# A Mamba and mixture-of-experts block: the FFN residual moves from four GpSimd passes to products with the unit matrix on TensorE

### Which function is being tuned?

```python
# x: (8, 1024, 256) f32; DM = 256, DI = 512, 16 states, 8 experts of which 2 are chosen
xn = layernorm(x)
h  = mamba(xn)                                # in_proj, conv of 4 taps, selective scan, out_proj
h  = ln(h + xn) * ln1_w + ln1_b               # h1
f  = leaky(h @ ffn_w1.T + ffn_b1)             # 256 -> 512
f  = f @ ffn_w2.T + ffn_b2                    # 512 -> 256
attn = ln(f + h) * ln2_w + ln2_b              # the residual f + h is what the change moves
out = x + attn + moe(xn)
```

### Which lines change?

For each block of 128 tokens, the four products of the second FFN layer leave their accumulation open, and two products with the unit matrix add the transposed h1T into the same PSUM tile, 128 columns each. h1T holds the scaled and shifted values already. The four GpSimd passes, their set-up addition and their semaphore are gone. VectorE's addition now takes the PSUM tile and the bias ffn_b2, spread over the partitions, in place of h1 and the PSUM tile. The write of the next h1T waits for the second FFN product of the chunk before in place of the first.

```diff
-        ln1_s = sb("ln1_s", [P, 3, DM])
+        fb2_s = sb("fb2_s", [P, DM])
@@ TensorE, attn(c), second FFN layer
                     for m in range(F):
                         t = pe.matmul(post_bank(c, j - j % 2)[:, j % 2 * DM:(j % 2 + 1) * DM], fT[:, m, j * P:(j + 1) * P],
-                                      f2_s[:, m, :], start=(m == 0), stop=(m == F - 1))
+                                      f2_s[:, m, :], start=(m == 0), stop=False)
+                    for k in range(K):
+                        t = pe.matmul(post_bank(c, j - j % 2)[:, j % 2 * DM + k * P:j % 2 * DM + (k + 1) * P], h1T[:, k, j * P:(j + 1) * P],
+                                      ident[:, :], start=False, stop=(k == K - 1))
                     if j % 2:
                         t.then_inc(s_f2mm, 1)
@@ VectorE, attn(c)
                     w.wait_ge(s_f2mm, 2 * c + r + 1)
-                    w.wait_ge(s_aff, 6 * c + 4)
                     w.wait_ge(s_h1tr, K * (c + 1))
-                    dve.tensor_tensor(h1[:, 2 * r:2 * r + 2, :], h1[:, 2 * r:2 * r + 2, :],
-                                      post_bank(c, 2 * r)[:, :].rearrange("p (j d) -> p j d", j=2), ALU.add).then_inc(s_hres, 1)
+                    w.wait_ge(s_hn, 2 * c + 1)
+                    w.wait_ge(s_wrest, N_WREST)
+                    dve.tensor_tensor(h1[:, 2 * r:2 * r + 2, :], post_bank(c, 2 * r)[:, :].rearrange("p (j d) -> p j d", j=2),
+                                      fb2_s[:, :].unsqueeze(1).to_broadcast([P, 2, DM]), ALU.add).then_inc(s_hres, 1)
@@ ScalarE, attn(c), write of h1T
-                    w.wait_ge(s_f1mm, F * c)
+                    w.wait_ge(s_f2mm, 2 * c)
@@ GpSimd, attn(c)
-                for r in range(2):
-                    yield at + 37 + r
-                    w.wait_ge(s_h1tr, K * (c + 1))
-                    w.wait_ge(s_b1, 1)
-                    pool.tensor_tensor(h1[:, 2 * r:2 * r + 2, :], h1[:, 2 * r:2 * r + 2, :],
-                                       ln1_s[:, 0:1, :].to_broadcast([P, 2, DM]), ALU.mult).then_inc(s_aff, 1)
-                for r in range(2):
-                    yield at + 36 + r
-                    w.wait_ge(s_aff, 6 * c + r + 1)
-                    pool.tensor_tensor(h1[:, 2 * r:2 * r + 2, :], h1[:, 2 * r:2 * r + 2, :],
-                                       ln1_s[:, 1:2, :].to_broadcast([P, 2, DM]), ALU.add).then_inc(s_aff, 1)
```

More of the change, by code:

```diff
@@ L39, in go, with build_block @@
             self.due = next(self.pieces, NEVER)
-def build_block(nc: bass.Bass, x, win, wconv, bconv, wx, wdt, alog, dvec, wout, ln1, ln1_rows, f1, fb1, f2,
+def build_block(nc: bass.Bass, x, win, wconv, bconv, wx, wdt, alog, dvec, wout, fb2, ln1_rows, f1, fb1, f2,
                 ln2, ln2_b, m1, mb1, m2, mb2, cent, wroute, ident_in, identb_in, sel_in, out):
@@ L161, in build_block @@
         N_MS = 4
-        s_b1 = sem("b1")
         s_bu, s_dA, s_scan, s_carry, s_hT, s_sum = (
@@ L279, in rest @@
                 for dst, src in ((mb1_s[:, :], mb1), (mb2_s[0:E, :], mb2),
-                                 (wout_s[:, :, :], wout), (ln1_s[:, :, :], ln1), (f1_s[:, :, :], f1), (fb1_s[:, :], fb1),
+                                 (wout_s[:, :, :], wout), (fb2_s[:, :], fb2), (f1_s[:, :, :], f1), (fb1_s[:, :], fb1),
                                  (f2_s[:, :, :], f2), (ln1_col[:, :, :], ln1_rows), (ln2_s[:, :], ln2),
@@ L958, in setup @@
                 pool.tensor_tensor(css[:, 0:1], css[:, 1:2], mhalf[0:E, 0:1], ALU.pow).then_inc(s_csp, 1)
[L960 to L964, removed]
             def pre(c):
@@ L1036, in attn @@
                     yield at + 60 + r
-                    w.wait_ge(s_aff, 6 * c + 5 + (0 if c == NC - 1 else r))
+                    w.wait_ge(s_aff, 2 * c + 1 + (0 if c == NC - 1 else r))
                     w.wait_ge(s_fin, 2 * c + r + 1)
@@ L1082, in moe @@
                                    ALU.subtract).then_inc(s_gsp, 1)
-            weave(FIRST, [Stream(setup()), Stream(offset())] + [Stream(f(c)) for c in range(NC) for f in (attn, moe, pre)], main)
+            weave(FIRST, [Stream(setup())] + [Stream(f(c)) for c in range(NC) for f in (attn, moe, pre)], main)
 def kernel(**inputs):
@@ L1116 @@
         "wout": rows(a[A + "out_proj_w"].T),
-        "ln1": every(a[A + "ln1_w"], a[A + "ln1_b"], a[A + "ffn_b2"]),
+        "fb2": every(a[A + "ffn_b2"])[:, 0, :],
         "ln1_rows": np.stack([rows(a[A + "ln1_w"]), rows(a[A + "ln1_b"])], 1),
```

### Where does the old version spend its time?

The page is one execution under the profiler, slowest core; times in us unless marked ns, Lnnn a source line. Parts: engine busy times, 40 slices in busy tenths (PEclk is TensorE's granted clock), DMA queues, the critical chain, the costliest instruction groups (busy, mean ns, idle before and its releaser), DMA issues.

```text
span 2391.2 us, 28868 instructions
## 1 busy us (share of the span) xinstructions
PE 2060.2 (86%) x9410; PEld 1327.3 (56%) x9410; DVE 2238.6 (94%) x3005; ACT 1501.7 (63%) x2183; POOL 1680.8 (70%) x1413
## 2 busy tenths in 40 slices
PE   6789897988989799897988989799898988989786
PEld 3356464654647456464655647456464654646554
DVE  4899999999999999999999999999999999999992
ACT  5656757657576666757667576666757657576641
POOL 3567686776867677686776867687686776878662
PEclk8879899999989999899998989999998998989898
DMA  4111111121111111111121111111111121111100
GB/s 144 45 32 40 45 47 46 41 66 41 52 42 54 48 41 58 48 48 43 41 67 41 54 41 53 49 41 58 49 48 41 41 67 41 52 42 49 44 28 13
DMA packets 85162, 116.05 MB, mean 49 GB/s; under 512 B 8898, under 2 KB 51283, under 8 KB 84884
## 3 DMA queue, kind: packets, MB, share of 16 engines
q1 hardware_dynamic: 85012, 114.21, 15.5%
HBM read 105.27 MB, written 8.91 MB: 48 GB/s over the span
## 4 chain that ended last, share of the span: by engine, by line
DVE 38%; PE 25%; POOL 16%; issue 15%; ACT 5%; DVEq 0%; SPq 0%; DMA 0%; POOLq 0%; ACTq 0%
DVE hrows L567 19%; DVE y L579 11%; POOL bu L928 9%; PE hT L330 5%; PE moe_ps L543 5%; PE side_ps L486 3%; PE side_ps L431 3%; PE side_ps L495 3%; DVE hid L729 2%; PE pre_ps L372 2%; DVE pre_ps L642 2%; POOL y L1016 2%; PE pre_ps L390 2%; POOL hres L1033 1%; ACT pre_ps L785 1%
## 5 line engine op out<-in xcount | busy, mean ns | idle before, releaser
L928 POOL TENSOR_TENSOR bu<-xs,bbc 128x1024 f32<-128x1024 f32 x512 | 1204.6, 2356 | 366.2 <-DVE hrows L567 316.3
L749 ACT ACTIVATE dA_ps<-dt,alog_s 128x512 f32<-128x512 f32 x1008 | 688.8, 688 | 717.5 <-DVE hrows L567 713.3
L330 PE MATMUL hT<-ident,hrows 128*128 128x128 f32 x4096 | 647.5, 291 | 202.1 <-DVE y L579 201.0
L579 DVE SCALAR_TENSOR_TENSOR y<-hT,cT,y 128x512 f32<-128x512 f32 x1024 | 745.5, 728 | 55.4 <-PE hT L330 52.8
L330 PEld LDWEIGHTS hT<-ident,hrows 128*128 128x128 f32 x4096 | 498.6, 148 | 508.6 <-DVE y L579 268.2
L567 DVE TENSOR_TENSOR_SCAN hrows<-dA_ps,carry,bu 128x512 f32<-128x512 f32 x504 | 641.3, 1272 | 0.0
L567 DVE TENSOR_TENSOR_SCAN hrows<-dA_ps,bu 128x512 f32<-128x512 f32 x504 | 610.7, 1212 | 3.4 <-ACT dA_ps L749 1.6
L510 PE MATMUL moe_ps<-xnT,m1w 128*128 128x512 f32 x512 | 244.9, 601 | 22.7 <-ACT hid L898 22.7
L543 PE MATMUL moe_ps<-m2w,hid 128*128 128x256 f32 x1024 | 247.7, 388 | 0.0
L543 PEld LDWEIGHTS moe_ps<-m2w,hid 128*128 128x128 f32 x1024 | 186.7, 191 | 42.3 <-issue 21.2
L372 PE MATMUL pre_ps<-xnT,win_s 128*128 128x512 f32 x244 | 141.3, 709 | 17.1 <-DVE glog L621 16.3
(11 more groups left out here) (185 smaller groups left out, 2423.7 us busy)
## 6 DMA issues: line engine op xcount, KB each, us to landing
bbc<-b_rows SPq DMA_DIRECT2D x256, 256.0 KB, 3.2
m1w<-in_m SPq DMA_DIRECT2D x128, 128.0 KB, 2.0
xn<-in_x SPq DMA_DIRECT2D x16, 512.0 KB, 4.9
xres<-in_x SPq DMA_DIRECT2D x16, 512.0 KB, 5.3
out_y<-hres SPq DMA_DIRECT2D x15, 512.0 KB, 4.3
win_s<-in_win SPq DMA_DIRECT2D x1, 1024.0 KB
f_s<-in_f SPq DMA_DIRECT2D x2, 512.0 KB
m2w<-in_m SPq DMA_DIRECT2D x8, 128.0 KB, 5.8
```

The lines of the kernel that those rows point to most:

```text
L330: t = pe.transpose(hT[i % NHT][:, g * P:(g + 1) * P], hrows[:, (q * G + g) % NH, j * P:(j + 1) * P], ident[:, :])
L579: dve.scalar_tensor_tensor(out=y[c % 2][:, j, :], in0=hT[i % NHT][:, :], scalar=cT[c % 2][:, j, n:n + 1], in1=y[c % 2][:, j, :], op0=ALU.m ...
L749: act.activation(dA_tile(s), dt[c % 2][:, g, :], ACT.Exp, scale=nega[:, g, n:n + 1]).then_inc(s_dA, 1)
L928: pool.tensor_tensor(bu[i % NBU][:, :, :], xs[c % 2][:, 2 * half:2 * half + 2, :], bbc[q % NBB][:, :].unsqueeze(1).to_broadcast([P, 2, T]) ...
```

### How long did it take before?

| what | number |
|---|---|
| time of the profiled execution | 2392.94 us |
| its span | 2391.2 us |
| VectorE busy | 2238.6 us (94%) |
| TensorE busy | 2060.2 us (86%) |
| GpSimd busy | 1680.8 us (70%) |
| ScalarE busy | 1501.7 us (63%) |
| VectorE idle ahead of the scans L567 | 0.0 and 3.4 us (two forms) |
| VectorE idle ahead of L579, ended by TensorE's L330 | 52.8 us, 92 times, longest 3.3 us |
| GpSimd idle ahead of L928, ended by VectorE's scan | 316.3 us, 210 times |

### What was predicted before the run?

VectorE, busy 94% of the span, was taken to bound the kernel. 2392.8 us plus 9 us for the woven chunks and 2.3 us at the end gave 2404 us, range 2392 to 2414.

### What happened to the run time?

New time over old: 1.0113, so slower.

The changed kernel took 2419.21 us (median of four, 2416.66 to 2419.84) beside 2391.56 us for the kernel before (median of four, 2389.79 to 2394.11); the ratio is 1.0113, 95% interval 1.0095 to 1.013. Measured once more beside the kernel before it was 1.0091 (1.0077 to 1.0104). I had forecast 2404 us, at most 2414.

The account below looks back on a forecast made before the run.

Parts of the forecast that it names:

- freeing GpSimd shortens nothing: GpSimd, all chunks: some 81 us of passes leave an engine already waiting 316.3 us for scans, so no time is gained.
- The first pair of blocks is split over two slots, and I count nothing for it: First pair of token blocks in each chunk: the added products there were given no cost.
- Other chunks will have more slack, so I take two thirds: 15 woven chunks, second pair: 13 us if all paid in full, cut to two thirds, 9 us.
- the price read from one chunk, 0.9 us: Second pair of a middle chunk: 1.16 less 0.28, about 0.9 us of new VectorE waiting per chunk.
- 1.16 us for the products: TensorE, two token blocks: eight added instructions of 128 columns, priced from the same-shaped D-skip products, take 1.16 us.
- 0.28 us of slack ahead of the multiply-add into y: Middle chunk, second pair: a transpose ends 0.28 us before the scan ahead of its reader is over.
- The end: Last chunk: VectorE waits directly for the second FFN product, so all four blocks' additions show, 2 x 1.16 = 2.3 us.

### Why was the prediction wrong?

**The main cause.** TensorE works in order, and the products with the unit matrix (0.61 us for each block of 128 tokens) stand ahead of things that VectorE, the busiest engine, needs next. The FFN of a chunk runs between the scans of the next one, its four blocks in two pairs. In the profiled run of the change VectorE loses 0.5 to 0.7 us around the first pair in each of 14 chunks, around the second pair 0.9 us (1.4 in the last), and at the end of the kernel 1.6 us: 8.0 + 13.9 + 1.6 = 23.5 us, against a measured growth of 27.6 us between the medians and 23.7 us between the profiled runs. Every one of six traces with both halves of the products shows 22.9 to 23.5 us there, with GpSimd's passes or without; with the products for one pair alone only that pair's share is there; without the products it is 0.3 us and the kernel took 0.9991 times the time before. That matmuls do not overtake one another is also what the Trainium skill says, page "TensorE: Matmul & The Clock Gate", section "The mechanism"; the trace agrees: in chunk 9 the four small transposes that VectorE waits for start at 1475.33 us, behind the last of the products, which start at 1474.79.

**That freeing GpSimd shortens nothing was right.** Its wait for the scans grew from 316.3 to 406.3 us, and with the passes gone and the products left out the time did not change (0.9973 to 1.0009).

**"The first pair of blocks is split over two slots, and I count nothing for it" was the step that failed.** The work there has too little slack. Behind the pair's second block, the gate products that VectorE multiplies into hid start 0.89 us later than before (5.79 us after the pair's first product in place of 4.90, in chunk 5), VectorE's waits for gate products go from 11 to 25, and the pair costs 8.0 us in all. With the products for this pair alone it cost 7.3 us.

**"Other chunks will have more slack, so I take two thirds" failed too.** The price was paid in every one of the 15 chunks, 0.89 to 0.91 us in 14 of them and 1.4 in the last: 13.9 us instead of 9. All but the last of them run the same weave.

**That the price read from one chunk, 0.9 us, came out is luck.** It was 1.16 us for the products less 0.28 us of slack ahead of the multiply-add into y, and neither term holds. The products of two blocks delay TensorE by 0.89 us, not 1.16: the next instruction starts 0.45 us after the first of a block's products. And the reader was the wrong one. It is not the multiply-add into y that waits, but, just ahead of it, VectorE's copy into the small tile cT (0.8 to 0.9 us, 14 times, 12.2 us). Its transposes are queued right behind the products, and in the kernel before they ended just as the copy came, so there was no slack and the 0.89 us were paid in full.

**The end: 2.3 us forecast, 1.6 measured.** VectorE's two waits grew by 0.7 and 0.9 us in place of 1.16 each.

**What I had not counted at all is TensorE's clock.** A stretch at 1.2 GHz that lasts 14 us near the products of the first FFN layer costs VectorE 4.7 us; a chunk start that is spared its short low stretch gives 1.3 to 1.6 us back. In the profiled run of the change the two kinds nearly cancel (0.1 us left of all that lies elsewhere), so on balance they add nothing to the 23.7 us. The spared chunk starts come with the products: the first eight slots of the chunks are 11.8 to 16.7 us shorter in sum in the six traces with all the products, and 3.0 us in the two without products that were set against the first trace; why is not shown. The long stretches come with the products or without, and move single runs of any of these kernels: the kernel before has one trace of 2391.2 us with no long stretch and one of 2398.3 with two; the whole change, shifted by one added VectorE instruction of 0.70 us in the first chunk, has a run of 2401.46 us with none, in which the places away from the products give back 14.3 us. With the products added and GpSimd's passes kept the time was only 1.0019 of the kernel before, though the same 23.3 us were lost; shifted by three such instructions, that kernel ran from 2398.58 to 2425.55 us. So a ratio by itself would have cleared the products, and the trace by place did not. Nor would runs at the same mean granted clock, 0.922, have cleared them: 2400.34 to 2406.48 us in 14 runs without the products, 2419.55 to 2425.55 in 13 runs with them.

**What stays open.** Over all runs the kernels with the passes kept came out lower (1.0019 and 1.0052) than those without (1.0059 to 1.0113). At the same clock they do not; eight of the ten runs behind the 1.0019 were granted 0.929 to 0.931, the ten unshifted runs of the change 0.920 to 0.924. Whether the passes shift the low-clock stretches a little in their favour, or this is the draw of these runs, was not settled. Nor was it traced why the other three runs of the change took 2 to 3 us more than the profiled one.

### What carries over to other kernels?

Work that was moved here from a waiting engine to one that the busiest engine reads from was paid in full where that engine's list had no slack: look for the reader behind each place where it is inserted, all of them, and do not discount a price that a regular weave will repeat in every round. Before trusting a ratio of half a per cent on such a kernel, compare runs at the same granted clock and set two traces against each other place by place; a constant loss at the inserted work and a wandering one at TensorE's low clock look the same in the total.

### What did the runs show of the hardware that I had not expected?

TensorE's granted clock falls to 1.2 GHz two or three times in every middle chunk of the kernel before, although the engine is busy 86% of the span. Which stretches are long, and which chunk starts are spared, differs between two traces of the same kernel, and an added 0.70 us in chunk 0 seems enough to change them: seven of ten runs with it were granted 0.925 to 0.932 on average, the ten runs of the change without it at most 0.924. Where a low stretch meets work that VectorE reads at once it is on the path: VectorE was busy 9.76 of 15 us from 858 to 873 us in the change, against 14.00 of 14 us for about the same work in the shifted run that had full clock there.

The window of the change behind that number (columns as for the chunk start above):

```profile
858.00:873.00 15.00, 15.00 (x31) 6.79 (x32) 9.76 (x12) 5.73 (x9) 5.18 (x3) 0.54 0.21 63
```

Four instructions of 128 columns (0.61 us from the first start to the last end) hold up the next instruction on TensorE by 0.45 us alone, 0.11 us each: to price an insertion, the distance between starts counts here, not the duration of the group.
